# Zero-padded key buffers filled by SBUF-to-SBUF DMAs in place of strip copies

## What was changed

The strip copies on ScalarE, VectorE and GpSimd are taken out. For each part and strip position one DMA copies two heads' strips from the key parts to `kpad`, all from the queue of SyncE; the first node's keys are now made as whole parts too. TensorE waits for all DMAs of a round before its scores, in place of a wait for the strip of the unit's last head. `k_hi` moves into `parts`, beside `k_lo`.

```diff
--- before.py
+++ after.py
@@ -145,9 +145,6 @@
 
     return sum(UNITS[j // TT] for j in range(i))
 
-
-
-FIRST_KEYS = [(t, n) for g in range(2) for t in range(TT) for n in range(4 * g, 4 * g + 4)]
 
 
 def of_unit(r, u):
@@ -211,7 +208,9 @@
 
         parts = sb("parts", [128, 2 * ID0], F32R)
         of_parts = lambda n: parts[:, 2 * N * n:2 * N * n + 2 * N].rearrange("p (g n) -> p g n", g=2)
-        qs, qt, k_lo = of_parts(0), of_parts(1), of_parts(2)
+        qs, qt = of_parts(0), of_parts(1)
+        k_both = parts[:, 4 * N:8 * N].rearrange("p (a g n) -> p a g n", a=2, g=2)
+        k_hi, k_lo = k_both[:, 0], k_both[:, 1]
 
         w1_parts = parts[:, :].rearrange("p (a n c) -> p a n c", a=2, n=4)
 
@@ -302,7 +301,6 @@
         f_rw = boT
         f_r = sb("f_r", [128, 2, NODES])
         nodes = outT[:, 0:NODES + 1, :]
-        k_hi = sb("k_hi", [128, 2, N], F32R)
         n_v = sb("n_v", [128, 2, TT, H1, 32])
         o_fin = xs
 
@@ -316,8 +314,8 @@
             "zeroed values_zeroed kc_pads_a kc_pads_b raw_scaled q_full qt_done qs_done r_score r_max_done r_exp_done r_turned copied_even "
             "copied_odd r_wide_done r_inv_full r_inv_done "
             "pv_full ctx_done c_y_full x3_var x3_rstd x3n_ready x3T_psum node_full node_done "
-            "fw_psum fw_done b_rows_full b_rows_done fb_full f_b_done f_b_lo fo_psum f_r_done k0_full k0_hi k0_lo "
-            "nk_full nk_hi_done nk_lo_done nk_pads_a nk_pads_b nv_full nv_done "
+            "fw_psum fw_done b_rows_full b_rows_done fb_full f_b_done f_b_lo fo_psum f_r_done k0_full k0_hi k0_lo k0_pads "
+            "nk_full nk_hi_done nk_lo_done nk_pads nv_full nv_done "
             "last_var last_rstd last_out"
         ).split()
         Z = {n: sem(n) for n in names}
@@ -387,6 +385,37 @@
             sp.dma_start(w12[:, 0:E * DFF], T["w2T"]).then_inc(Z["in_w2"], 16)
             sp.dma_start(be_flat, T["be_at"]).then_inc(Z["in_be"], 16)
             sp.dma_start(raw[:, :, :], T["raw"].rearrange("p (c w) -> p c w", c=NODES)).then_inc(Z["in_raw"], 16)
+
+            halves = lambda a: a.rearrange("p g (h s) -> p h g s", h=2)
+            sp.wait_ge(Z["zeroed"], 1)
+            for part, done, pads in ((0, "xk_hi_done", "kc_pads_a"), (1, "xk_done", "kc_pads_b")):
+
+                sp.wait_ge(Z[done], 2)
+                for j in range(4):
+                    rows = slice(32 * j, 32 * j + 32)
+                    for h in range(2):
+                        sp.dma_start(kpad[rows, part, h, j:H1:4, :].bitcast(F32),
+                                     halves(c_k[rows, part, :, :])[:, h].bitcast(F32)).then_inc(Z[pads], 16)
+
+            sp.wait_ge(Z["r_score"], before(TT))
+            for t in range(TT):
+
+                sp.wait_ge(Z["k0_lo"], 2 * t + 2)
+                cols = slice(128 * t, 128 * t + 128)
+                for j in range(4):
+                    rows = slice(32 * j, 32 * j + 32)
+                    for part in range(2):
+                        sp.dma_start(kpad[rows, 0, part, j:H1:4, cols].bitcast(F32),
+                                     k_both[rows, part, :, cols].bitcast(F32)).then_inc(Z["k0_pads"], 16)
+            for c in range(1, NODES):
+
+                sp.wait_ge(Z["nk_lo_done"], 2 * c)
+                sp.wait_ge(Z["r_score"], before(2 * c))
+                for j in range(4):
+                    rows = slice(32 * j, 32 * j + 32)
+                    for part in range(2):
+                        sp.dma_start(kpad[rows, c % 2, part, j:H1:4, :].bitcast(F32),
+                                     k_both[rows, part, :, :].bitcast(F32)).then_inc(Z["nk_pads"], 16)
             for t in range(TT):
                 sp.wait_ge(Z["last_out"], t + 1)
                 sp.dma_start(out[128 * t:128 * t + 128, :], o_fin[:, t, :]).then_inc(Z["stored"], 16)
@@ -475,14 +504,6 @@
             pool.wait_ge(Z["pv_pair"], PAIRS)
             g.memset(kpad[:, 1, :, :, :].bitcast(F32), 0.0).then_inc(Z["zeroed"], 1)
             rstd_of(ln_var[1], ln_rstd[1])
-            pool.wait_ge(Z["zeroed"], 1)
-            pool.wait_ge(Z["xk_done"], 2)
-            for n in range(H1):
-
-                gr, rows = n // 4, slice(32 * (n % 4), 32 * (n % 4) + 32)
-                g.tensor_scalar(kpad[rows, 1, :, n, :], c_k[rows, 1, gr, :].bitcast(F32).rearrange("p (h s) -> p h s", h=2),
-                                1.0, None, ALU.mult).then_inc(Z["kc_pads_b"], 1)
-            pool.wait_ge(Z["kc_pads_b"], H1)
             pool.wait_ge(Z["in_raw"], 16)
             for c in range(NODES):
 
@@ -495,28 +516,12 @@
 
                 pool.wait_ge(var_sem, t + 1)
                 g.tensor_tensor(rstd[:, t:t + 1], var_e[:, t:t + 1], pow_c[:, 0:1], ALU.pow).then_inc(out_sem, 1)
-
-            def key_pads(c):
-
-
-                pool.wait_ge(Z["r_score"], before(2 * c))
-                for part, src, done, pads in ((0, k_hi, "nk_hi_done", "nk_pads_a"), (1, k_lo, "nk_lo_done", "nk_pads_b")):
-                    pool.wait_ge(Z[done], 2 * c)
-                    for n in range(H1):
-                        rows = slice(32 * (n % 4), 32 * (n % 4) + 32)
-                        g.tensor_scalar(kpad[rows, c % 2, part, n, :], src[rows, n // 4, :].bitcast(F32), 1.0, 0.0,
-                                        ALU.mult, ALU.add).then_inc(Z[pads], 1)
-
 
             pool.wait_ge(Z["f_b_done"], 1)
             g.tensor_scalar(f_b[:, 1], f_b[:, 0], cst[:, C_LOROWS:C_LOROWS + 1], None, ALU.mult).then_inc(Z["f_b_lo"], 1)
             for t in range(TT):
                 rstd_step(Z["x3_var"], Z["x3_rstd"], t)
             pool.wait_ge(Z["x3_rstd"], TT)
-            for c in range(1, NODES):
-                key_pads(c)
-            pool.wait_ge(Z["nk_pads_a"], H1 * (NODES - 1))
-            pool.wait_ge(Z["nk_pads_b"], H1 * (NODES - 1))
             for t in range(TT):
                 rstd_step(Z["last_var"], Z["last_rstd"], t)
 
@@ -867,12 +872,13 @@
                 free = before(i) + u - (3 if r == 0 else 2) + 1
                 if free > 0:
                     pe.wait_ge(Z["r_exp_done"], free)
-                h = 4 * g + at[-1]
-                for part in "ab":
-                    if r == 1:
-                        pe.wait_ge(Z["k0_hi" if part == "a" else "k0_lo"], FIRST_KEYS.index((TT - 1, h)) + 1)
-                    else:
-                        pe.wait_ge(Z[f"nk_pads_{part}" if r else f"kc_pads_{part}"], H1 * max(r - 2, 0) + h + 1)
+                if r == 0:
+                    pe.wait_ge(Z["kc_pads_a"], 16 * 8)
+                    pe.wait_ge(Z["kc_pads_b"], 16 * 8)
+                elif r == 1:
+                    pe.wait_ge(Z["k0_pads"], 16 * 16)
+                else:
+                    pe.wait_ge(Z["nk_pads"], 16 * 8 * (r - 1))
                 for n, j in enumerate(at):
                     for part in range(2):
                         last = mm(ps[:, score_bank(i, u), nk * n:nk * n + nk], qs[:, g, 128 * t:128 * t + 128],
@@ -949,7 +955,7 @@
                 src = EDGES[c][1][1]
                 pe.wait_ge(Z["node_done"], TT * src + TT)
                 if c == 1:
-                    pe.wait_ge(Z["k0_lo"], len(FIRST_KEYS))
+                    pe.wait_ge(Z["k0_lo"], 2 * TT)
                 else:
                     pe.wait_ge(Z["nk_lo_done"], 2 * (c - 1))
                 for g in range(2):
@@ -1167,13 +1173,6 @@
                     w1_hi(n + 4)
                 if n - 2 in FOLD_AT:
                     fold_copy(FOLD_AT.index(n - 2))
-                if n >= CHUNKS // 2 - H1:
-
-                    if n == CHUNKS // 2 - H1:
-                        act.wait_ge(Z["zeroed"], 1)
-                    h = n - (CHUNKS // 2 - H1)
-                    rows = slice(32 * (h % 4), 32 * (h % 4) + 32)
-                    a.copy(kpad[rows, 0, :, h, :], c_k[rows, 0, h // 4, :].bitcast(F32).rearrange("p (h s) -> p h s", h=2)).then_inc(Z["kc_pads_a"], 1)
             for c in range(len(FOLD_AT), NODES):
                 fold_copy(c)
             xT_copy(2, 2, 0)
@@ -1225,7 +1224,9 @@
                 act.wait_ge(Z["nk_full"], c)
                 if c >= 2:
                     act.wait_ge(Z["nk_lo_done"], 2 * (c - 1))
-                    act.wait_ge(Z["nk_pads_a"], H1 * (c - 1))
+                    act.wait_ge(Z["nk_pads"], 16 * 8 * (c - 1))
+                else:
+                    act.wait_ge(Z["k0_pads"], 16 * 16)
                 for g in range(2):
                     a.activation(k_hi[:, g, :], ps[:, 4, N * g:N * g + N], ACT.Identity,
                                  bias=f_b[:, 2, c, g:g + 1]).then_inc(Z["nk_hi_done"], 1)
@@ -1250,17 +1251,14 @@
             node_out(0)
             q_lo_rows(2)
             act.wait_ge(Z["f_b_done"], 1)
-            for m, (t, n) in enumerate(FIRST_KEYS):
-
-                if m == 4:
+            for t in range(TT):
+
+                if t:
                     node_out(1)
                 act.wait_ge(Z["k0_full"], t + 1)
-                if n >= 4:
-
```

(31 more changed lines are left out.)

## What the kernel has to compute

```python
def _L1_xattn_ref(x, y, ...):                 # x: 256 x 128, y: 512 x 96 of each core
    q = x @ Wq + bq; k = y @ Wk + bk; v = y @ Wv + bv        # 8 heads of 16
    weight = softmax(einsum('bhqd,bhkd->bhqk', q, k) / sqrt(16))
    return einsum('bhqk,bhkd->bhqd', weight, v) @ Wo + bo

def _L1_ffn_ref(inputs, ew, act_w, We, be, Wq, Wk, Wv, Wo, ...):
    nodes = {-1: inputs}
    for c in range(6):
        nsrc = min(c + 1, 5); snode = c - nsrc
        q = ew[c, 0] * (nodes[c - 1] @ We[eq] + be[eq])
        k = ew[c, 1] * (nodes[snode] @ We[ek] + be[ek])
        v = ew[c, 2] * (nodes[snode + nsrc // 2] @ We[ev] + be[ev])
        o = _mha(q, k, v, Wq[c], Wk[c], Wv[c], Wo[c])        # 8 heads of 16
        nodes[c] = act_w[c] * o + q
    return layernorm(nodes[5]) * ln_g + ln_b
```

## The kernel as it stood

| | before |
|---|---|
| time, median of 3 runs | 288.27 us (288.01 to 290.19) |
| the profiled execution's own time | 289.54 us |
| its span, slowest core (all cores) | 287.7 us (277.7 to 287.7) |
| TensorE matmuls busy | 252.4 us, 88% |
| VectorE busy | 198.8 us, 69% |
| ScalarE busy | 180.0 us, 63% |
| GpSimd busy | 95.2 us, 33% |
| DMA | 2924 packets, 14.01 MB |
| GpSimd key strips of the node rounds (L507) | 80 instructions, 32.3 us busy |
| ScalarE key strips of the second attention (L1176) | 8 instructions, 0.616 us each |
| DMA share of the core, 203.8 to 218.6 us | 0.01 |

### Profiler output for the unedited kernel

One profiled execution on the slowest core, in us unless ns is written; L12 is line 12 of the kernel. 1 busy time (PEld: TensorE's weight loads), 2 busy tenths in 40 slices (PEclk: granted clock), 3 DMA queues, 4 the chain that ended last, 5 costly groups with the idle time before them and its releaser, 6 DMA issues.

```text
span 287.7 us, 5901 instructions; the slowest of 8 cores (277.7 to 287.7 us)
## 1 busy us (share of the span) xinstructions
PE 252.4 (88%) x2041; PEld 191.1 (66%) x2041; DVE 198.8 (69%) x490; ACT 180.0 (63%) x507; POOL 95.2 (33%) x150
## 2 busy tenths in 40 slices
PE   3489999999999999699996989569898989898980
PEld 1143565666667657599994767468787878797860
DVE  0265278876857574898575786777878887888754
ACT  2131467666646443557966855678888988787850
POOL 1059660341000048799100000004435352626001
PEclk9999999999979999999999999859999999999997
DMA  6992000000005149700000000000000000000000
GB/s 114 277 289 60 0 0 5 0 2 0 0 2 210 82 149 405 299 0 2 0 3 0 2 0 2 1 0 2 0 2 3 3 0 2 0 3 2 0 2 19
DMA packets 2924, 14.01 MB, mean 49 GB/s; under 512 B 496, under 2 KB 752, under 8 KB 2512
## 3 DMA queue, kind: packets, MB, share of 16 engines
q1 hardware_dynamic: 2896, 13.64, 14.6%
HBM read 13.51 MB, written 0.13 MB: 47 GB/s over the span
## 4 chain that ended last, share of the span: by engine, by line
PE 72%; DVE 12%; ACT 6%; issue 4%; DMA 3%; POOL 1%; SPq 1%; POOLq 0%; DVEq 0%; ACTq 0%
PE ps L878 10%; PE ps L890 9%; PE ps L682 6%; PE ps L915 6%; PE ps L665 6%; PE ps L654 6%; PE ps L786 3%; DMA cst<-in_cst 3%; PE ps L767 2%; DVE r_nm L1557 2%; PE ps L580 2%; PE ps L593 2%; DVE w L1563 2%; PE ps L956 2%; DVE parts L1570 1%
## 5 line engine op out<-in xcount | busy, mean ns | idle before, releaser
L1203 ACT ACTIVATE pq<-ps,r_nm 128x256 f32<-128x256 f32 (+1 forms) x112 | 56.0, 511 | 4.5 <-DVE r_nm L1557 3.3
L878 PE MATMUL ps<-kpad,parts 128*128 128x256 f32 (+1 forms) x224 | 47.1, 331 | 4.6 <-DVE kpad L1666 2.4
L1557 DVE TENSOR_REDUCE r_nm<-ps 128x2 f32<-128x512 f32 (+1 forms) x64 | 43.6, 685 | 9.4 <-PE ps L878 9.1
L890 PE MATMUL ps<-cst,pq 128*128 128x128 f32 x256 | 40.2, 281 | 6.2 <-DVE w L1563 5.2
L1093 ACT ACTIVATE pq<-ps,nm 128x508 f32<-128x508 f32 x32 | 22.0, 687 | 30.0 <-DVE nm L1386 29.8
L890 PEld LDWEIGHTS ps<-cst,pq 128*128 128x128 f32 x256 | 29.8, 144 | 11.7 <-issue 6.1
L878 PEld LDWEIGHTS ps<-kpad,parts 128*128 128x128 f32 x224 | 32.2, 199 | 7.7 <-issue 7.4
L507 POOL TENSOR_SCALAR kpad<-k_hi 32x256 fp32r<-32x256 f32 x40 | 16.3, 407 | 45.0 <-ACT k_hi L1230 27.3
L1209 ACT COPY w<-ps 128x512 f32<-128x512 f32 x32 | 18.8, 589 | 11.9 <-PE ps L890 11.4
L1563 DVE COPY w<-ps 128x512 f32<-128x512 f32 x32 | 21.9, 685 | 3.5 <-PE ps L890 3.5
L1203 ACT ACTIVATION_READ_ACCUMULATOR pq<-ps,r_nm 128x1 f32 x112 | 23.2, 207 | 0.0
(11 more groups left out here) (230 smaller groups left out, 534.8 us busy)
## 6 DMA issues: line engine op xcount, KB each, us to landing
raw<-in_raw SPq DMA_DIRECT2D x1, 3840.0 KB, 18.6
w<-in_w1T SPq DMA_DIRECT2D x1, 2048.0 KB, 7.5
w<-in_w2T SPq DMA_DIRECT2D x1, 2048.0 KB, 10.2
probs<-in_up SPq DMA_DIRECT2D x2, 512.0 KB, 11.2
cst<-in_cst SPq DMA_DIRECT2D x1, 524.0 KB, 9.4
w_qo<-in_w_qo SPq DMA_DIRECT2D x2, 256.0 KB, 9.8
w_qo<-in_w_qo SPq DMA_DIRECT2D x1, 512.0 KB, 11.7
w_kvc<-in_w_kv SPq DMA_DIRECT2D x2, 192.0 KB, 8.1
```

Source lines behind the costliest of these rows:

```text
L878: last = mm(ps[:, score_bank(i, u), nk * n:nk * n + nk], qs[:, g, 128 * t:128 * t + 128], all_keys(r, part, 4 * g + j), start=(part == 0), ...
L890: last = pe.transpose(ps[:, 2 + u % 2, 128 * n:128 * n + 128], pq[:, at % 4, 128 * n:128 * n + 128], ident)
L1203: last = a.activation(pq[:, place % 4, nk * n:nk * n + nk], ps[:, score_bank(i, u), nk * n:nk * n + nk], ACT.Exp, bias=r_nm[:, t, h:h + 1] ...
L1557: v.tensor_reduce(r_nm[:, t, 4 * g + at[0]:4 * g + at[-1] + 1], ps[:, score_bank(i, u), :].rearrange("p (n k) -> p n k", n=len(at)), AX.X, ...
```

## On the chip

Slower: a run takes 14.0% more time than it did.

The changed kernel takes 329.39 us (median of 4 runs, 327.85 to 330.63) against 288.61 us for the kernel before beside it (288.01 to 290.19): 1.1402 times as long, 95% interval 1.1351 to 1.1453, some 40 us slower.

A forecast was written before the change was run, and what follows sets the result against it. The prediction took a chain between engines as the bound, with in-order TensorE held by each node round's first score: 288.3 + 11.5 (five rounds) + 1 (first node) - 0.3 (ScalarE copies) = 300.5 us, range 292 to 308.

The forecast's parts named there:

- The direction and its place: Node rounds: removed GpSimd strips are not waited for; transfers after the remainder delay first scores; 0.88 for slower by over 1%.
- the term for the landing of eight 64 KB transfers: Between node rounds: all eight land about 4 us after the remainder, 2.3 us late per round, 11.5 us over five.
- The sum: Whole kernel: 288.3 + 11.5 + 1 - 0.3 = 300.5 us.
- The first node was put at 1 us: First node's scores: wait for wide keys until 189.4, but VectorE's strips held the second row maximum; about 1 us lost.
- some 3.5 us of transfers: First node: added to wide keys at about 185.9, these transfers put the keys' arrival at 189.4.
- the freed VectorE strips: First node: VectorE's strips held the second row maximum until 190.22, so only about 1 us is lost.
- The second attention was put at 0.3 us gained: Expert loop: eight removed ScalarE copies, 4.9 us, lie beside a busy TensorE and count for 0.3 us.
- The strongest way to the other side: Node rounds: eight transfers land within 1.7 us, no round waits, about 287.5 us; chances 0.08 within 1%, 0.04 faster.

## Review

### Why the prediction was wrong, and where it was right

The forecast was 300.5 us, in a range of 292 to 308; the kernel takes 329.39 us against 288.61 before, a ratio of 1.1402. The main cause of the slowdown is the time that SyncE's queue needs to issue each DMA, 0.585 us and 0.63 from one to the next, with eight of them in a row between the last key part of a node round and its first score: the queue is busy for 4.98 us, and the score begins 6.58 us after that key part where it began 1.72 us after it before. With the same bytes in half as many DMAs the ratio fell to 1.0915, and with the same DMAs on two queues to 1.0876.

- The direction and its place were right: the strips that were replaced were not what TensorE waited for, and the transfers, issued only after the key remainder and all awaited together, hold the first score of each round. With the strips of rounds 2 to 6 copied by GpSimd again the ratio was 1.0253, so 33 of the 40 us lie there.
- The step that failed is the term for the landing of eight 64 KB transfers, "about 4 us" after the remainder. It was put together from a store that lands in 1.5 us and a load that lands in 3.5 us, as if the eight left together. One transfer did land near the first of these, in 2.0 us. But the queue took 4.98 us to issue the eight, and the score began 6.58 us after the remainder. So each round waits 4.6 us where 2.3 were forecast, 23 us in five rounds where 11.5 were.
- The sum put the clock at nothing. In the first 3 us behind each wait the granted clock was 0.50 to 0.52, where the later rounds of the kernel before ran at 1.00. In three rounds compared one by one TensorE's busy time for the same matmuls grew by 1.4, 2.5 and 2.0 us, and with the wait that is all of the growth of 6.1, 7.1 and 6.6 us. By an estimate from these three it makes about 10 us over five rounds. The trace of the kernel before had shown the sign, where the first node's keys were made. In 182 to 186 us TensorE was busy for 1.27 of 4 us, and in the stretch behind it the clock was 0.50 (length, then busy time and count of PE, PEld, DVE, ACT, POOL, the granted clock, DMA share, GB/s):

```profile
...
182.00:186.00 4.00, 1.27 (x6) 0.92 (x7) 3.18 (x10) 3.02 (x10) 0.43 (x1) 0.87 0.00 0
186.00:190.20 4.20, 1.82 (x8) 1.52 (x8) 3.84 (x11) 3.91 (x13) 0.00 (x0) 0.50 0.00 0
...
```

- The first node was put at 1 us. Its wide keys were there no later than forecast, at 183.90 us against 185.9. The step "some 3.5 us of transfers" was the same error with sixteen issues: they took 10.01 us, the scores waited 11.1 us, and this part lost 8.7 us, by the ratio with the second attention alone moved to DMAs (0.9952) and that with the first node moved as well (1.0253). That the freed VectorE strips would give time back was true, but small beside it: the first two row maxima of the node started 2.24 us apart and now start 0.86 us apart.
- The second attention was put at 0.3 us gained; done alone it gave a ratio of 0.9952 (0.9916 to 0.9988), 1.4 us. The sixteen issues are there too, but in that run they end at 127 us and the scores start at 155.
- The strongest way to the other side, eight transfers landing side by side within 1.7 us, did not come: transfers issued from one queue start 0.63 us apart, so eight can't land within 4.4 us (seven gaps of 0.63), whatever one of them takes.

The Trainium skill, "DMA: Bandwidth & Descriptors", Rules for kernel authors, says that spreading DMAs over several issuing engines does not help bandwidth and saves only the sequencers' issue time. The runs here bear out its second half: on two queues the wait of a round fell from 4.61 to 2.42 us, and what was saved was issue time. Bandwidth was not what was short: the DMA share of the changed kernel's rounds is 0.11. No run here shows what two queues do to bandwidth.

### What to carry to other kernels

Where DMAs stand between a producer and a consumer, count the issues on their queue before the bytes: n issues in a row cost n - 1 times the step from one issue to the next plus one landing, here seven times 0.63 us plus 2.0 us, 6.4 us. In its place stood copies of 0.4 us on a GpSimd that had time for them, which handed the keys over strip by strip. Moving such copies to DMAs paid here only in the second attention, where 27 us lay between the last issue and the first score. The keys are held as a rounded part and a remainder, and half of the row need not have stood behind the remainder: the rounded part was done 4.5 us before it, with SyncE's queue idle. No run issued its four transfers in that gap, or let the first score wait for its own two heads alone, so what these would give is open. Where a change puts a wait into a stretch that runs at full clock, look at the granted clock behind earlier waits of the profile and add what the slower matmuls cost.

### What the runs showed of the hardware

- One SBUF-to-SBUF issue of SyncE took 0.585 to 0.600 us (medians of all runs) for 32, 64 and 128 KB and for 64 or 128 pieces. From ScalarE's queue it took 0.61 us, and both queues issued at the same time, with single issues of up to 1.13 us. The loads from HBM that SyncE issues at 86 and 101 us of the changed kernel took 0.33 to 0.43 us to issue.
- In the node rounds of the changed kernel a transfer of 64 KB from SBUF to SBUF landed 2.0 us after its issue began and one of 32 KB after 1.9 us; one of 128 KB, in the kernel with half as many issues, after 2.6 us. Beside the 3840 KB load from HBM the 64 KB transfers of the second attention took 7.7 us in the changed kernel (medians).
- Waits of 2.6 to 4.7 us in TensorE's work, one in every 19 to 22 us, were followed by a granted clock of 0.50 most times, but not each time: with half as many issues the matmuls behind one wait of 2.62 us ran at full speed, four in 0.72 us, and behind the four others of 2.6 to 2.7 us they took 1.19.
